# Softmax sums of an attention layer: reciprocals on VectorE by way of DRAM, products copied out of PSUM first

## The edit

ScalarE no longer makes the reciprocals. At a pair's end VectorE copies both banks (128x1024, sums and products) to a buffer `U` in SBUF, one of three, and PV of the next pair waits for that copy alone. The sync engine then sends the two rows of 512 sums to `rs` as 128x8, VectorE takes the reciprocal of that, the sync engine stores the result to DRAM (`rr_s`) and loads it back, each row spread over 64 partitions, into `rb` (two buffers now). VectorE's `norm` multiplies `U` with `rb`, both in SBUF. In the plan the quantised transposes (`qts`) come first among the background jobs. Scratch buffers `qt`, `qc` and `qm` are cut from 2048 to 1408 columns (and in proportion).

```diff
@@ -24,6 +24,7 @@
 SIXTH_UP = float(np.nextafter(np.float32(1.0 / 6.0), np.float32(1.0)))
 N_CORES = 8
 NB = 6
+NU = 3
 NQOPS = 10
 
 
...
@@ -186,7 +187,7 @@
     def begin(job):
         nonlocal cur
         if not cur:
-            for lst in (urgent, ops, wo, qts):
+            for lst in (qts, urgent, ops, wo):
                 if lst and lst[0] == job:
                     lst.pop(0)
                     break
...
@@ -214,14 +215,14 @@
         can_qk = qk < NE and steps[qk][0] <= swept and (qk < 2 or at("E", qk - 2) <= t)
         n = 0 if pv == NE else steps[pv][0] * 8 + steps[pv][1]
         can_pv = pv < qk and at("E", pv) <= t and (
-            steps[pv][2] > 0 or n == 0 or at("norm", n - 1) <= t)
+            steps[pv][2] > 0 or n == 0 or at("cp", n - 1) <= t)
         job = None
         m = cur[0] if cur else len(jobs)
         if at("ev", m - 2) <= t - .1:
             if cur:
                 job = jobs[cur[0]]
             else:
-                for lst in (urgent, ops, wo, qts):
+                for lst in (qts, urgent, ops, wo):
                     if lst and ready(lst[0], t):
                         job = lst[0]
                         break
...
@@ -255,17 +256,12 @@
         return None
 
     def ac_next(t):
-        nonlocal nGD, nfin, nA, nO, nR, nwo, ex
+        nonlocal nGD, nA, nO, nR, nwo, ex
         if nGD < NS and job_at("ev", "G3", nGD) <= t:
             ac.append(("GD", nGD))
             done[("GD", nGD)] = t + .75
             nGD += 1
             return .6
-        if nfin < 8 * NS and at("PV", pair_last(nfin)) <= t:
-            ac.append(("fin", nfin))
-            done[("fin", nfin)] = t + 1.9
-            nfin += 1
-            return 1.75
         if nA < NT and at("st", nA) <= t:
             ac.append(("A", nA))
             done[("A", nA)] = t + .75
...
@@ -302,7 +298,21 @@
         return None
 
     def ve_next(t):
-        nonlocal nnorm, nev, nnb, nst, nap, nob, no1, no2, qc, qi
+        nonlocal ncp, nrc, nnorm, nev, nnb, nst, nap, nob, no1, no2, qc, qi
+        if ncp < 8 * NS and ncp < nnorm + NU and at("PV", pair_last(ncp)) <= t:
+            ve.append(("cp", ncp))
+            done[("cp", ncp)] = t + 1.4
+            done[("d1", ncp)] = t + 4.5
+            spev.append((t + 1.3, ("r1", ncp)))
+            ncp += 1
+            return 1.3
+        if at("d1", nrc) <= t:
+            ve.append(("rc", nrc))
+            done[("fin", nrc)] = t + 6.
+            spev.append((t + .2, ("r2", nrc)))
+            spev.append((t + 3., ("r3", nrc)))
+            nrc += 1
+            return .2
         if at("fin", nnorm) <= t:
             s, w = nnorm // 8, nnorm % 8
             if s < 2 or job_at("pe", "OP", 4 * (s - 2) + 3, 1) <= t:
...
@@ -509,16 +520,19 @@
             AOn = sba("AOn", [128, 2, NCC, 512], BF16)
             expb = sba("expb", [128, NB, 2, 512], BF16)
             sqb = sba("sqb", [128, 9, 512], BF16)
-            rb = sba("rb", [128, 512])
+            rb = sba("rb", [128, 2, 512])
+            U = sba("U", [128, NU, 2, 512])
+            rs = sba("rs", [128, NU, 8])
+            rr = sba("rr", [128, NU, 8])
             x_t = sba("x_t", [128, 2, C])
             xnl_t = sba("xnl_t", [128, 2, C], BF16)
             ot = sba("ot", [128, 2, C])
             st_s = sba("st_s", [128, 2, C], BF16)
             qv = sba("qv", [128, 2, 2048])
-            qt = sba("qt", [128, 2048])
-            qc = sba("qc", [128, 2048], BF16)
+            qt = sba("qt", [128, JH])
+            qc = sba("qc", [128, JH], BF16)
             qo = sba("qo", [128, 2, 2048], BF16)
-            qm = sba("qm", [128, 4, 128])
+            qm = sba("qm", [128, 4, JH // 16])
             stg = sba("stg", [128, 2, 8, 128], BF16)
 
         lnrep = AOn[:].rearrange("p a b c -> p (a b c)").bitcast(F32)
...
@@ -721,6 +738,35 @@
                 sp.dma_start(out=dst, in_=src.unsqueeze(0).broadcast_to([128, C])
                              ).then_inc(sm, 16)
 
+            def spread_sums(n):
+
+                sp.wait_ge(cp_ve, n + 1)
+                if n >= NU:
+                    sp.wait_ge(rc_ve, n - NU + 1)
+                for h in range(2):
+                    row = 64 * (1 - h)
+                    sp.dma_start(out=rs[:, n % NU, 4 * h:4 * h + 4],
+                                 in_=U[row:row + 1, n % NU, h, :]).then_inc(d_rs[n % NU], 16)
+
+            def store_recip(n):
+                sp.wait_ge(rc_ve, n + 1)
+                if n >= 2:
+
+                    sp.wait_ge(d_rb[n % 2], 32 * (n // 2))
+                sp.dma_start(out=rr_s[n % 2].rearrange("a (p c) -> p a c", c=4),
+                             in_=rr[:, n % NU, :].rearrange("p (a c) -> p a c", c=4)
+                             ).then_inc(o_rr[n % 2], 16)
+
+            def load_recip(n):
+
+                sp.wait_ge(o_rr[n % 2], 16 * (n // 2 + 1))
+                if n >= 2:
+                    sp.wait_ge(aon_ve, n - 1)
+                for h in range(2):
+                    sp.dma_start(out=rb[64 * h:64 * h + 64, n % 2, :],
+                                 in_=rr_s[n % 2, h:h + 1, :].broadcast_to([64, 512])
+                                 ).then_inc(d_rb[n % 2], 16)
+
             for it in plan["sp"]:
                 if it[0] == "x":
                     load_x(it[1])
...
@@ -732,6 +778,12 @@
                     store_q(it[1])
                 elif it[0] == "s":
                     store_s(it[1])
+                elif it[0] == "r1":
+                    spread_sums(it[1])
+                elif it[0] == "r2":
+                    store_recip(it[1])
+                elif it[0] == "r3":
+                    load_recip(it[1])
                 elif it[0] == "lnrep":
                     rows(lng, lng_d, d_lng)
                     rows(lnb, lnb_d, d_lnb)
...
@@ -946,16 +998,32 @@
                                         ors[:, gt % 2:gt % 2 + 1], lnob[:], ALU.mult,
                                         ALU.add).then_inc(st_ve, 1)
 
+            def pv_copy(n):
+
+                ve.wait_ge(pv_pe, pair_end(n))
+                if n >= NU:
+                    ve.wait_ge(aon_ve, n - NU + 1)
+                ve.tensor_copy(U[:, n % NU, :, :], ps_o[:, 0:2, :]).then_inc(cp_ve, 1)
+
+            def recip(n):
+
+                ve.wait_ge(d_rs[n % NU], 32 * (n // NU + 1))
+                if n >= NU:
+
+                    ve.wait_ge(o_rr[(n - NU) % 2], 16 * ((n - NU) // 2 + 1))
+                ve.reciprocal(rr[:, n % NU, :], rs[:, n % NU, :]).then_inc(rc_ve, 1)
+
             def norm(n):
 
                 s, w = n // 8, n % 8
-                ve.wait_ge(rb_ac, n + 1)
+                ve.wait_ge(d_rb[n % 2], 32 * (n // 2 + 1))
+                ve.wait_ge(cp_ve, n + 1)
                 if w == 0 and s >= 2:
                     ve.wait_ge(bg_pe, job_of[("OP", 4 * (s - 2) + 3, 1)] + 1)
-                step(ve.tensor_tensor(AOn[0:64, s % 2, w, :], ao0[0:64, :], rb[0:64, :],
-                                      ALU.mult))
-                ve.tensor_tensor(AOn[64:128, s % 2, w, :], ao1[64:128, :], rb[64:128, :],
-                                 ALU.mult).then_inc(aon_ve, 1)
+                step(ve.tensor_tensor(AOn[0:64, s % 2, w, :], U[0:64, n % NU, 0, :],
+                                      rb[0:64, n % 2, :], ALU.mult))
+                ve.tensor_tensor(AOn[64:128, s % 2, w, :], U[64:128, n % NU, 1, :],
+                                 rb[64:128, n % 2, :], ALU.mult).then_inc(aon_ve, 1)
 
             q0 = 0
 
...
@@ -1025,6 +1093,10 @@
             for it in plan["ve"]:
                 if it[0] == "ev":
                     evac(it[1])
+                elif it[0] == "cp":
+                    pv_copy(it[1])
+                elif it[0] == "rc":
+                    recip(it[1])
                 elif it[0] == "norm":
                     norm(it[1])
                 elif it[0] == "q":
...
@@ -1194,16 +1266,6 @@
                 ac.wait_ge(gl_ac, s + 1)
                 ac.activation(gl[:], gl[:], AF.Exp, scale=0.5).then_inc(gd_ac, 1)
 
-            def sums(n):
-
-                ac.wait_ge(pv_pe, pair_end(n))
-                if n > 0:
-                    ac.wait_ge(aon_ve, n)
-                ac.activation(rb[0:64, :], ao0[64:128, :], AF.Ln).then_inc(rl_ac, 1)
-                ac.activation(rb[64:128, :], ao1[0:64, :], AF.Ln).then_inc(rl_ac, 1)
-                ac.wait_ge(rl_ac, 2 * n + 2)
-                ac.activation(rb[:], rb[:], AF.Exp, scale=-1.0).then_inc(rb_ac, 1)
-
             def out_rs(gt):
                 ac.wait_ge(omv_ve, gt + 1)
                 if gt > 0:
...
@@ -1242,8 +1304,6 @@
             for it in plan["ac"]:
                 if it[0] == "E":
                     exponential(it[1])
-                elif it[0] == "fin":
-                    sums(it[1])
                 elif it[0] == "A":
                     ln_A(it[1])
                 elif it[0] == "kvb":
...
@@ -1451,7 +1511,7 @@
                 j0 = 128 * max(k - 4 * s, 0)
                 pe.wait_ge(ex_ac, e + 1)
```

(12 more changed lines are left out.)

## The computation

```python
# x [8, 4096, 1024], one sequence for each core
xn = layernorm(x)
# attention: 16 heads of 64, one shared k and v, causal
q  = layernorm(xn) @ w_q.T                 # scaled
k, v = split(layernorm(xn) @ w_kv.T)       # k scaled
attn = softmax(causal(q @ k.T))            # per head
s  = layernorm((attn @ v) @ w_out.T)
# feed-forward; fq rounds blocks of 16 to 4-bit floats and scales back
h  = silu(fq(xn) @ fq(w_gate).T) * (fq(xn) @ fq(w_up).T)
g  = silu(fq(h) @ fq(w_down).T)
out = x + s * g
```

## Where the time went without the edit

| what | value |
|---|---|
| time, median of 3 runs | 2744.2 us (2743.21 to 2846.34) |
| profiled execution: its own time | 2743.62 us |
| profiled execution: its span | 2742.1 us |
| TensorE busy | 2375.5 us (87%) |
| VectorE busy | 2030.6 us (74%) |
| ScalarE busy | 1765.6 us (64%) |
| exponentials of the steps (line 1228) | 621.0 + 593.9 us |
| ScalarE idle ahead of them | 78.9 + 46.1 us |
| copy of 128x512 f32 out of PSUM by VectorE (line 909), mean | 689 ns |
| mean granted TensorE clock, slowest core | 0.939 |

### One profiled run, no edit

One profiled execution on the slowest core, in us unless ns is written; L12 is line 12 of the kernel. 1 busy time (PEld: TensorE's weight loads), 2 busy tenths in 40 slices (PEclk: granted clock), 3 DMA queues, 4 the chain that ended last, 5 costly groups with the idle time before them and its releaser, 6 DMA issues.

```text
span 2742.1 us, 41512 instructions; the slowest of 8 cores (2730.1 to 2742.1 us)
## 1 busy us (share of the span) xinstructions
PE 2375.5 (87%) x13128; PEld 996.5 (36%) x13128; DVE 2030.6 (74%) x2364; ACT 1765.6 (64%) x2148; POOL 4.2 (0%) x20
## 2 busy tenths in 40 slices
PE   2898989899899899989888539999999999999997
PEld 1443333233233233323222114444444444444443
DVE  5688785774956963897950338888888888888885
ACT  0557889999899899999999224444444444444442
POOL 0000000000000000000000000000000000000000
PEclk9898999999999999999999869999999999999998
DMA  7312120110211210221210351111111111111111
GB/s 155 115 55 66 36 89 17 66 59 25 90 38 47 78 32 9 78 88 48 86 42 1 123 180 35 57 57 50 54 54 51 52 55 55 52 54 54 54 47 46
DMA packets 53358, 167.85 MB, mean 61 GB/s; under 512 B 6304, under 2 KB 10400, under 8 KB 52000
## 3 DMA queue, kind: packets, MB, share of 16 engines
q1 hardware_dynamic: 52704, 165.17, 19.2%
q10 hardware_dynamic: 448, 0.03, 0.0%
HBM read 122.19 MB, written 42.99 MB: 60 GB/s over the span
## 4 chain that ended last, share of the span: by engine, by line
PE 45%; DVE 28%; issue 14%; ACT 9%; DMA 3%; SPq 1%; DVEq 1%; ACTq 0%
PE ps_o L1455 8%; PE ps_o L1399 7%; PE ps_o L1457 6%; PE ps_a L1438 5%; PE ps_b L1438 4%; ACT expb L1228 4%; DVE hu L1088 4%; DVE hg L1086 4%; PE ps_b L1486 3%; PE ps_b L1489 3%; PE ps_a L1489 2%; PE ps_a L1486 2%; DVE hq L1113 2%; DVE hm L1075 2%; DVE hg L1100 2%
## 5 line engine op out<-in xcount | busy, mean ns | idle before, releaser
L1228 ACT ACTIVATE expb<-ps_a,nbias 128x1024 bf16<-128x1024 f32 x576 | 621.0, 1078 | 78.9 <-PE ps_a L1438 38.0
L1228 ACT ACTIVATE expb<-ps_b,nbias 128x1024 bf16<-128x1024 f32 (+1 forms) x576 | 593.9, 1031 | 46.1 <-PE ps_b L1438 17.5
L1455 PE MATMUL ps_o<-expb,VhX 128*128 128x512 bf16 (+3 forms) x1152 | 441.6, 384 | 7.4 <-DVE AOn L957 3.6
L1457 PE MATMUL ps_o<-expb,VhX 128*128 128x512 bf16 (+3 forms) x1152 | 433.3, 378 | 0.0
L1486 PE MATMUL ps_b<-wg_sb,xqF 128*128 128x512 bf16 (+1 forms) x768 | 299.6, 390 | 38.4 <-ACT hu L1277 37.5
L1520 PE MATMUL ps_o<-wd_sb,hqT 128*128 128x512 bf16 x1408 | 311.1, 381 | 1.6 <-ACT hqT L1285 1.6
L1486 PE MATMUL ps_a<-wg_sb,xqF 128*128 128x512 bf16 (+1 forms) x768 | 279.4, 364 | 26.3 <-DMA wu_sb<-wquT_s 26.3
L1489 PE MATMUL ps_b<-wu_sb,xqF 128*128 128x512 bf16 (+1 forms) x768 | 295.9, 386 | 0.0
L1489 PE MATMUL ps_a<-wu_sb,xqF 128*128 128x512 bf16 (+1 forms) x768 | 279.3, 364 | 0.0
L1438 PE MATMUL ps_b<-QT,KT 64*128 64x512 bf16 (+2 forms) x1152 | 218.8, 374 | 60.8 <-ACT expb L1228 54.1
L1438 PE MATMUL ps_a<-QT,KT 64*128 64x512 bf16 (+1 forms) x1152 | 226.2, 386 | 36.5 <-ACT expb L1228 28.7
(11 more groups left out here) (135 smaller groups left out, 3473.2 us busy)
## 6 DMA issues: line engine op xcount, KB each, us to landing
x_t<-L_attn_x SPq DMA_DIRECT2D x32, 512.0 KB, 4.4
xr<-L_attn_x SPq DMA_DIRECT2D x32, 512.0 KB, 4.4
out<-g_sb SPq DMA_DIRECT2D x32, 512.0 KB, 3.0
xv<-L_attn_x SPq DMA_DIRECT2D x30, 512.0 KB, 3.5
qv<-L_ffn_w_gate SPq DMA_DIRECT2D x22, 512.0 KB, 3.6
qv<-L_ffn_w_up SPq DMA_DIRECT2D x22, 512.0 KB, 3.5
qv<-L_ffn_w_down SPq DMA_DIRECT2D x16, 704.0 KB, 4.3
s_s<-st_s SPq DMA_DIRECT2D x32, 256.0 KB, 2.0
```

The source lines that it names most:

```text
L1228: ac.activation(expb[:, e % NB, :, j0:512], simp[:, :, j0:512], AF.Exp, bias=nbias[:, s % 2, w:w + 1]).then_inc(ex_ac, 1)
L1455: pe.matmul(ao0[:, j0:512], VhX[:, k, 0:128], expb[:, e % NB, 0, j0:512], start=(k == 0), stop=(k == kvmax - 1), skip_group_check=True)
L1457: pe.matmul(ao1[:, j0:512], VhX[:, k, 64:192], expb[:, e % NB, 1, j0:512], start=(k == 0), stop=(k == kvmax - 1), skip_group_check=True).t ...
```

## On the chip

Run time went up by 1.3%.

The changed kernel took 2777.2 us in the median of 4 runs (2773.7 to 2798.3) against 2743 to 2755 us for the kernel before: a ratio of 1.0133, 95% interval 1.0109 to 1.0157. It is slower by some 36 us, a little over 1%.

A forecast was written before the change was run, and what follows sets the result against it. In attention ScalarE sets the pace where pairs are long, and TensorE waits at each pair's end. Of 73 us freed after 400 us, 50 to 55 counted: 2744 less 50, about 2695 us, 8 in 10 between 2645 and 2765.

The forecast's parts named there:

- ScalarE is rid of 116 us: Attention, every pair: two logarithms and the exponential leave ScalarE, 40.4 + 38.0 + 37.7 = 116 us, 1.8 us a pair.
- From pair 24 on the change wins 73 us, TensorE catches this at 50 to 55, and the first three sets win nothing: After 400 us, 40 pairs x 1.8 us; TensorE's small idle time limits it; earlier, VectorE's new work takes back the gain.
- the sum: Attention gain: 73 us after 400 us, counted as 50 to 55; nothing from the first three sets; 2744 less 50.
- the row of 280 of 300 us: TensorE's busy time from 1000 to 1300 us in the kernel before; its 20 us idle was taken to limit the gain.
- Copy and reciprocal cost VectorE some 1.6 us a pair: Each pair's end: a 128x1024 copy and tiny reciprocal add near 1.6 us on VectorE, 100 us in all.
- VectorE is busy 204 of 300 us and has the room: Attention, 1000 to 1300 us: VectorE busy 204 of 300 us, so it can take 100 us of new work.
- The transfers, 2.0 to 4.4 us each, are off TensorE's path unless VectorE stands waiting: Between copy and product: three transfers per pair, 2.0 to 4.4 us each, delay TensorE only if in-order VectorE waits for one.
- The strongest way to the other side: Transfers queue behind 512 KB loads, VectorE stands 2 us at 64 pairs, quantising outlasts attention: about 2810 us; over 2% slower: 0.13.
- Transposes first move work and remove none: Background jobs: putting the quantised transposes first moves work without removing any, so no gain was counted for it.

## Afterwards

### Why the prediction was wrong

The forecast was 2695 us, with a range of 2645 to 2765; the kernel took 2777 us, slower than the kernel before instead of faster. The main cause: VectorE, which works through its list in order, came to the reciprocal and the product before their transfers had landed, and all that stood behind them in the list, the copy that frees the banks for TensorE and the emptying of PSUM for projections and transposes among them, waited too. It stood 158.0 + 26.5 us for them in the changed kernel, and TensorE's waits for VectorE in the attention rose from 29 to 125 us. With the transfers and so the waits left out, and every engine's list as it was, the kernel took 2626.6 us. With nothing altered but the plan's slots (10.0 us instead of 6.0 from reciprocal to product, the load back at 4.6 instead of 3.0 us; the other work in the lists shifts with them), it took 2667.9 us instead of 2777.2; with the product's slot alone, 2678 to 2683; with the load back's alone, 2786 to 2795. So it is not the sync engine's standing nor the added work, and the transfers as such, well placed, cost 41 of some 150 us; what made the change slower is the place of the waiting instruction in VectorE's list.

- *ScalarE is rid of 116 us.* Right: the logarithms and the exponential are gone, and ScalarE's busy time fell by 107 us on the page.
- *From pair 24 on the change wins 73 us, TensorE catches this at 50 to 55, and the first three sets win nothing.* Mis-sized. With the transfers left out and all else kept, the kernel took 2626.6 us against 2742.3 before, 116 us less. On core 1, 34 us were won by the end of the first three sets and 88 us after them, against 0 and 50 to 55 in the sum. The idle time of TensorE's busy row was no bound, for the busy time shrank too: from 400 to 1300 us TensorE ran at a granted clock of 0.99 to 1.00, where it had 0.95 to 0.98, and filled 287 to 293 of 300 us; up to the feed-forward of core 1 its busy time fell by 55 us and its idle time by 67. The Trainium skill (Trainium Kernel Development and Optimization, Performance Expectations) says that matmul busy time is a bad measure of how close a kernel is to its roofline; this case agrees in so far as the row of 280 of 300 us left room for a gain of that size.
- *Copy and reciprocal cost VectorE some 1.6 us a pair.* Right: 1220 + 200 ns.
- *VectorE is busy 204 of 300 us and has the room.* Right for the added work: without the transfers VectorE did all of it, busy 279 of 300 us, and the kernel was the fastest of all. Idle time is no room for a stand, though: what VectorE lacked was not time but the freedom to go on past an instruction whose data are not there.
- *The transfers, 2.0 to 4.4 us each, are off TensorE's path unless VectorE stands waiting.* This is the step that failed: the sum has no term for the stand, and the transfers cost some 150 us. Their prices held (2.0, 3.4 and 3.8 us in the median) and the exception was the rule: 57 of 64 products waited. The plan's 6.0 us between reciprocal and product could have been held against the bounds then at hand: two transfers in a row, at 2.0 to 4.4 us each, with their issues. It took 8.8 us in the median.
- *The strongest way to the other side: transfers queue behind loads of 512 KB, VectorE stands some 2 us at each pair, about 2810 us.* The stand was the mechanism, and its size was near: (158.0 + 26.5) / 64 is 2.9 us a pair. It was named and then left out of the sum. The 2810 us are not worked out (64 x 2 us are 128 us by themselves), so that 2777 lies near them is in part luck. Quantising did not outlast the attention, though; its last step started at 1355 us, the last exponential at 1540.
- *Transposes first move work and remove none.* Wrong as a price of nothing: with them last again the changed kernel took 2867 to 2871 us, since the last step of quantising then came 145 us after the last exponential, and the feed-forward waited for it.

The loss of 36 us is thus a gain of some 116 us less some 150 us for the transfers. The gain is that of the freed engines and of the transposes put first together; the kernel before with the transposes first was not run, so the share of each is open. Of the 150 us, 109 lay in the slots; with the slots moved, 41 remain. On core 1 the attention then ends 23 us later than without transfers, and the way from the last pair to the feed-forward is 7.5 us longer, for the last pair's transfers have nothing to hide behind; together that is all of the 29 us by which this core is longer. The slowest core, which sets the time, loses more (2666 against 2623 us), and that was not taken apart.

### What to carry to other kernels

An instruction that waits for a transfer costs an in-order engine little if it stands late enough in its list, and holds up everything behind it if it stands too early (126.5 us of stands in this attention with the product 6.0 us after the reciprocal in the plan, 17.7 us with 10.0 us and the load back moved too, the last six pairs aside); when a step is moved from an idle path into a round trip through DRAM, add up the landings and issues of that trip, and place the consumer after that sum, not before. In a list made ahead of time, the latencies from which it is made are tuning values of the kernel: read them off the trace (idle ahead of the consumer, by releaser) before judging the idea. And judge an engine's room by what stands behind its waits, not by its share of busy time.

### What was not expected of the hardware

The round trip of 4 KB through DRAM, store and load back over 64 partitions each, took no less than 6.6 us from the reciprocal's start to the product's in any of 64 pairs of the changed kernel, and up to 17.5 us in the first set, where loads of 512 KB were in flight. That is no floor: with the transposes last again the shortest took 5.6 us. The store of 4 KB alone landed after 3.4 us in the median, longer than the 2.6 us of a store of 256 KB. The Trainium skill (DMA: Bandwidth & Descriptors, Anatomy of one DMA — SWDGE (gpsimd) path) gives some 2.0 us as the fixed part of a transfer on the gpsimd path. These transfers are issued by the sync engine, so the figure is not stated for them: the spread of 2 KB inside SBUF comes out at the same 2.0 us, the small store does not, and the measurement decides.

TensorE's mean granted clock rose with the waits taken away, from 0.938 on core 1 of the changed kernel to 0.954 with the slots moved and 0.959 without the transfers. 1.00 is 2.4 GHz throughout; a mean below it holds stretches at 1.2 GHz. One such stretch in the kernel before shows at 1451.2 us, after TensorE had stood 2.57 us at a pair's end: its next products took 0.61 us, where they take 0.39 us at the upper level (core 7).

```profile
1448.24 0.39 PE L1438 MATMUL ps_a<-QT,KT 64*128 64x512 bf16 x2 [0.55 <-ACT expb L1228]
...
1451.20 0.61 PE L1438 MATMUL ps_b<-QT,KT 64*128 64x512 bf16 x2 [2.57 <-ACT expb L1228]
```
